# Eight of 416 columns of a sorted table are written row by row by SyncE, the rest by GpSimd

**Profiler page.** One profiled execution on the slowest core, in us unless ns is written; L12 is line 12 of the kernel. 1 busy time (PEld: TensorE's weight loads), 2 busy tenths in 40 slices (PEclk: granted clock), 3 DMA queues, 4 the chain that ended last, 5 costly groups with the idle time before them and its releaser, 6 DMA issues.

```text
span 1221.0 us, 20835 instructions
## 1 busy us (share of the span) xinstructions
PE 599.7 (49%) x5439; PEld 489.1 (40%) x5439; DVE 737.8 (60%) x2964; ACT 349.9 (29%) x1391; POOL 871.7 (71%) x872
## 2 busy tenths in 40 slices
PE   0233121210000000001588888888888888889783
PEld 0010000000000000001577777777777777778672
DVE  8865233233131322100498898989989898898766
ACT  1122121211000000000154444445454454454342
POOL 3777777777777777776777777777777777777401
PEclk9999999999999999999798888878889788797765
DMA  9302101101000000003966666656656566666600
GB/s 305 101 11 57 34 19 37 46 10 46 10 10 10 11 10 11 10 11 94 326 167 173 167 172 165 173 160 180 171 154 180 152 167 173 172 167 166 90 2 26
DMA packets 105328, 126.52 MB, mean 104 GB/s; under 512 B 21294, under 2 KB 88716, under 8 KB 103802
## 3 DMA queue, kind: packets, MB, share of 16 engines
q1 hardware_dynamic: 70490, 69.82, 19.3%
q0 software_dynamic: 34432, 52.44, 17.7%
q10 hardware_dynamic: 288, 2.93, 0.6%
HBM read 107.55 MB, written 17.55 MB: 102 GB/s over the span
## 4 chain that ended last, share of the span: by engine, by line
POOL 70%; issue 22%; DVE 3%; PE 2%; DMA 1%; ACT 0%; POOLq 0%; DVEq 0%; ACTq 0%; SPq 0%
POOL got L438 36%; POOL sorted_rows L424 34%; PE psum L742 1%; DMA got<-dst_table,entries 1%; DVE picked L829 1%; PE psum L798 0%; DVE mix L1206 0%; PE psum L793 0%; DVE mix L1211 0%; DVE mix L1203 0%; DVE mix L1208 0%; ACT gate_n L622 0%; DMA entries<-sorted_rows 0%; DMA src_i<-in_src_dram 0%; PE psum L718 0%
## 5 line engine op out<-in xcount | busy, mean ns | idle before, releaser
L438 POOL DMA_INDIRECT got<-dst_table,entries x440 | 443.9, 1009 | 138.6 <-issue 133.8
L424 POOL DMA_INDIRECT sorted_rows<-pay,addr x416 | 415.8, 1000 | 144.4 <-issue 126.5
L698 PE MATMUL psum<-window,onehot_T 125*128 125x144 bf16 x1320 | 185.8, 259 | 34.1 <-DVE hidden L1021 23.7
L679 PE MATMUL psum<-ident_b,onehot 128*126 128x128 bf16 x440 | 53.6, 255 | 290.3 <-DVE onehot L1011 290.3
L701 PE MATMUL psum<-edge_w,feat_T 100*128 100x144 bf16 x1320 | 186.2, 259 | 0.0
L679 PEld LDWEIGHTS psum<-ident_b,onehot 128*126 128x126 bf16 x440 | 42.4, 165 | 296.5 <-DVE onehot L1011 291.8
L742 PE MATMUL psum<-scaled,onehot_f 128*125 128x65 f32 x880 | 134.7, 308 | 37.9 <-DVE acc L1108 35.5
L875 DVE TENSOR_TENSOR edge_rest<-edges,pay 128x256 f32<-128x256 f32 (+2 forms) x27 | 11.2, 413 | 226.5 <-ACT pay L465 226.5
L1021 DVE TENSOR_TENSOR hidden<-psum,got 128x288 f32<-128x288 f32 x220 | 99.4, 452 | 77.2 <-DMA got<-dst_table,entries 57.0
L742 PEld LDWEIGHTS psum<-scaled,onehot_f 128*125 128x125 f32 x880 | 124.3, 221 | 43.5 <-DVE acc L1108 40.7
L698 PEld LDWEIGHTS psum<-window,onehot_T 125*128 125x128 bf16 x1320 | 117.3, 115 | 41.4 <-issue 26.6
(11 more groups left out here) (187 smaller groups left out, 944.6 us busy)
## 6 DMA issues: line engine op xcount, KB each, us to landing
window<-src_table SPq DMA_DIRECT2D x440, 108.0 KB
got<-dst_table,entries POOLq DMA_INDIRECT x440
sorted_rows<-pay,addr POOLq DMA_INDIRECT x416, 2.1
entries<-sorted_rows SPq DMA_DIRECT2D x4, 1352.0 KB, 10.8
sorted_rows<-pad_rows SPq DMA_DIRECT2D x2, 1430.0 KB, 12.8
sorted_rows<-pad_rows ACTq DMA_DIRECT2D x2, 1430.0 KB, 14.1
src_table<-tab_split SPq DMA_DIRECT2D x5, 540.0 KB
dst_table<-tab_dst SPq DMA_DIRECT2D x5, 507.8 KB
```

The source lines that it names most:

```text
L424: g.indirect_dma_start(sorted_rows, bass.IndirectOffsetOnAxis(ap=addr[0:lanes, CUTS[c] + k:CUTS[c] + k + 1], axis=0), pay[s][0:lanes, k, : ...
L438: g.indirect_dma_start(got[s][:, k, :], None, dst_table, bass.IndirectOffsetOnAxis(ap=entries[:, i * OCT + k, C_DST:C_DST + 1].bitcast(U32 ...
L679: t.transpose(onehot_ps[q][:, k % QUAD, :], onehot[i % TURNED][:, k, :], ident_b[:, :])
L698: t.matmul(o, onehot_T[i % TURNED][0:LO, k, :], window[par][0:LO, k, part * H1:(part + 1) * H1], start=(part == 0), stop=False)
```

**Starting point.**

- time, median of 3 runs: 1222.88 us (1220.75 to 1223.86)
- profiled execution, its own time: 1222.76 us
- its span: 1221.0 us
- GpSimd busy: 871.7 us (71% of the span)
- VectorE busy: 737.8 us (60%)
- TensorE matmuls busy: 599.7 us (49%)
- ScalarE busy: 349.9 us (29%)
- 416 scatters of the first stage: 415.8 us busy, 144.4 us idle before them
- 440 gathers of the second stage: 443.9 us busy, 138.6 us idle before them
- chain that ended last: GpSimd 70%, issue 22%

**Reference program.**

```python
N_NODES, N_EDGES, D, ED = 3125, 53125, 64, 16        # src, dst: (53125,) node numbers
h0 = jnp.maximum(_layernorm(x, axis=-1), 0.0)

lin_x = h0 @ W_lin.T + b_lin
feat = jnp.concatenate([h0[src], edge_weights, h0[dst]], axis=1)
h = jax.nn.relu(feat @ W_att1.T + b_att1)
scores = (h @ W_att2.T + b_att2)[:, 0]
m = jax.ops.segment_max(scores, src, num_segments=num_nodes)
e = jnp.exp(scores - m[src])
denom = jax.ops.segment_sum(e, src, num_segments=num_nodes)
alpha = e / denom[src]
msg = jax.ops.segment_sum(alpha[:, None] * lin_x[dst], src, num_segments=num_nodes)
gi = h0 @ W_ih.T + b_ih
gh = msg @ W_hh.T + b_hh                              # then a GRU cell: r, z, n
new_h = (1.0 - z) * n + z * msg
out = x + jnp.where(deg[:, None] > 0, new_h, h0)
```

**Patch.** Eight chunks (3, 6, 9, ... 24) are "helped". GpSimd leaves out the last column of each. For that column VectorE writes the 128 row numbers once more as floats (`lane_at`), TensorE turns them into one row of PSUM, VectorE copies that to 16-bit integers on one partition (`lanes_at`), and SyncE loads them into registers, sixteen at a time, and writes each of the 128 rows with a DMA of its own. The payload buffer is filled again when both the scatters and these rows have landed; all helped chunks use buffer 0. In SyncE's order one helped chunk stands ahead of each of the five pairs of table stores, and three stand behind them. TensorE makes the node tables chunk by chunk instead of in one loop, so that the turns lie between.

```diff
@@ -7,6 +7,7 @@
 BF16 = mybir.dt.bfloat16
 I32 = mybir.dt.int32
 U32 = mybir.dt.uint32
+U16 = mybir.dt.uint16
 ALU = mybir.AluOpType
 ACT = mybir.ActivationFunctionType
 AX = mybir.AxisListType
@@ -26,6 +27,8 @@
 CHUNKS = len(CUTS) - 1
 TWOS = (HI + 1) // 2
 ODD = 512.0
+HELPED = tuple(range(3, CHUNKS - 2, 3))
+AT_ONCE = 16
 QUAD = 4
 OCT = 8
 TILES = 440
@@ -162,6 +165,8 @@
         place_t = eb("place_t", [P, SPAN])
         place_u = eb("place_u", [P, SPAN])
         addr = eb("addr", [P, COLS], U32)
+        lane_at = eb("lane_at", [P, 1])
+        lanes_at = [eb(f"lanes_at{par}", [1, P], U16) for par in range(2)]
         pay = [eb(f"pay{s}", [P, SPAN, PAY], I32) for s in range(PAYS)]
         edge_rest = eb("edge_rest", [P, SPAN, ED])
         mean = eb("mean", [LO, HI])
@@ -240,6 +245,9 @@
         addr_ready, edge_high, edge_rest_ready, edge_mid, pay_ready = sems(
             "addr_ready", "edge_high", "edge_rest_ready", "edge_mid", "pay_ready")
         scattered = sems(*[f"scattered{s}" for s in range(PAYS)])
+        helped = sems(*[f"helped{s}" for s in range(PAYS)])
+        lane_at_ready, lanes_ps, lanes_at_ready, lanes_read = sems(
+            "lane_at_ready", "lanes_ps", "lanes_at_ready", "lanes_read")
         var_ready, std_ready, h_ready = sems("var_ready", "std_ready", "h_ready")
         hcT_made, hcT_ready, tab_made, tab_kept, tab_rest_ready, tab_mid, tab_split_ready, tables_out = sems(
             "hcT_made", "hcT_ready", "tab_made", "tab_kept", "tab_rest_ready", "tab_mid", "tab_split_ready",
@@ -275,6 +283,7 @@
         tot_T_at = banks[1][0:HI, 32:33]
         upto_at = banks[1][0:HI, 40:41]
         diff_at = banks[1][0:HI, 48:49]
+        lanes_ps_at = banks[1][0:1, 64:64 + P]
         wide_at = banks[0][0:AUG, 64:64 + GI]
         end_at = banks[6][:, 0:TILES]
         owner_at = banks[7][:, 0:TILES]
@@ -313,8 +322,14 @@
         def piece_of(tile):
             return next(n for n in range(1 + PIECES) if tile < entry_piece(n).stop)
 
+        def own_columns(c):
+            return size(c) - 1 if c in HELPED else size(c)
+
         def scatters(s, c):
-            return 16 * sum(size(k) for k in range(c) if k % PAYS == s)
+            return 16 * sum(own_columns(k) for k in range(c) if k % PAYS == s)
+
+        def row_writes(s, c):
+            return 16 * P * sum(1 for k in HELPED if k < c and k % PAYS == s)
 
         def unit(u):
             return slice(u * UNIT, min(HI, (u + 1) * UNIT))
@@ -366,16 +381,41 @@
 
             src_table_v = src_table.rearrange("(c p) f -> p c f", c=PAIR_BASE)
             dst_table_v = dst_table.rearrange("(p c) f -> p c f", c=HI)
+            def write_lanes(c):
+                s, j = c % PAYS, HELPED.index(c)
+                sp.wait_ge(lanes_at_ready, j + 1)
+                sp.wait_ge(pay_ready, c + 1)
+                for a in range(0, P, AT_ONCE):
+                    loads, at = nc.values_load_multi_w_load_instructions(
+                        lanes_at[j % 2][0:1, a:a + AT_ONCE], engines=[mybir.EngineType.SP], min_val=0,
+                        max_val=TILES * P - 1,
+                        skip_runtime_bounds_check_because="ranks of edges in a table that holds every rank")
+                    if a + AT_ONCE == P:
+                        loads[-1].then_inc(lanes_read, 1)
+                    for p in range(AT_ONCE):
+                        sp.dma_start(sorted_rows[bass.ds(at[p], 1), :], pay[s][a + p:a + p + 1, size(c) - 1, :]
+                                     ).then_inc(helped[s], 16)
+
+            def last_chunk_of(column):
+                return COLUMNS_AT + column // 2
+
+            helped_yet = 0
             for c in range(0, HI, TAB_OUT):
+                while helped_yet < len(HELPED) and HELPED[helped_yet] <= last_chunk_of(c + TAB_OUT - 1):
+                    write_lanes(HELPED[helped_yet])
+                    helped_yet += 1
                 sp.wait_ge(tab_split_ready, c + TAB_OUT)
                 sp.dma_start(src_table_v[:, c:c + TAB_OUT, :],
                              tab_split[:, c:c + TAB_OUT, :, :].rearrange("p c s f -> p c (s f)")
                              ).then_inc(tables_out, 16)
                 sp.dma_start(dst_table_v[:, c:c + TAB_OUT, :], tab_dst[:, c:c + TAB_OUT, :]
                              ).then_inc(tables_out, 16)
+            for c in HELPED[helped_yet:]:
+                write_lanes(c)
             sp.wait_ge(tables_out, TABLES_OUT)
             sp.wait_ge(maps_ready, 1)
             for s in range(PAYS):
+                sp.wait_ge(helped[s], row_writes(s, CHUNKS))
                 sp.wait_ge(scattered[s], scatters(s, CHUNKS))
 
             def load_entries(n):
@@ -419,7 +459,7 @@
                 s = c % PAYS
                 pool.wait_ge(pay_ready, c + 1)
                 pool.nop(nofuse=True)
-                for k in range(size(c)):
+                for k in range(own_columns(c)):
                     lanes = SPARE if CUTS[c] + k == FULL else P
                     g.indirect_dma_start(
                         sorted_rows,
@@ -460,6 +500,8 @@
                 s = c % PAYS
                 if c >= PAYS:
                     act.wait_ge(scattered[s], scatters(s, c))
+                if row_writes(s, c):
+                    act.wait_ge(helped[s], row_writes(s, c))
                 act.wait_ge(edges_in[edge_piece(c)], 16)
                 n = size(c)
                 s_.activation(parts_of(pay[s])[:, 0:n, 0, :], edges[:, span(c), :], ACT.Copy
@@ -654,8 +696,14 @@
             t.matmul(end_at, diff_T[:, :], past[:, :], start=True, stop=True)
             t.matmul(owner_at, ones[0:HI, :], past[:, :], start=True, stop=True).then_inc(maps_ps, 1)
 
-            pe.wait_ge(h_ready, 1)
-            for k in range(HI):
+            def turn_lanes(c):
+                j = HELPED.index(c)
+                pe.wait_ge(lane_at_ready, j + 1)
+                pe.wait_ge(lanes_at_ready, j)
+                pe.nop(nofuse=True)
+                t.matmul(lanes_ps_at, lane_at[:, :], ident, start=True, stop=True).then_inc(lanes_ps, 1)
+
+            def make_column(k):
                 pe.wait_ge(hcT_ready, max(0, k - 1))
                 pe.nop(nofuse=True)
                 t.transpose(hcT_ps[k % 2], h[:, k, :], ident[0:LO, 0:LO]).then_inc(hcT_made, 1)
@@ -666,6 +714,13 @@
                 pe.nop(nofuse=True)
                 w1 = wp[0:AUG, LAYOUT["w1"][0]:LAYOUT["wih"][1]]
                 t.matmul(tab_ps[k % 2], hcT[k % 2][:, :], w1, start=True, stop=True).then_inc(tab_made, 1)
+
+            pe.wait_ge(h_ready, 1)
+            for c in range(CHUNKS):
+                if c in HELPED:
+                    turn_lanes(c)
+                for k in columns_of(c):
+                    make_column(k)
 
             entries_v = entries[:, :, :].rearrange("p t w -> p (t w)")
 
@@ -866,6 +921,18 @@
                                                in1=place[:, 0:n], op0=ALU.mult, op1=ALU.add))
                 v.scalar_tensor_tensor(out=addr[:, span(c)], in0=place_u[:, 0:n], scalar=float(TILES),
                                        in1=place_t[:, 0:n], op0=ALU.mult, op1=ALU.add).then_inc(addr_ready, 1)
+                if c in HELPED:
+                    dve.wait_ge(lanes_ps, HELPED.index(c))
+                    v.scalar_tensor_tensor(out=lane_at[:, :], in0=place_u[:, n - 1:n], scalar=float(TILES),
+                                           in1=place_t[:, n - 1:n], op0=ALU.mult, op1=ALU.add
+                                           ).then_inc(lane_at_ready, 1)
+
+            def keep_lanes(c):
+                j = HELPED.index(c)
+                if j >= 2:
+                    dve.wait_ge(lanes_read, j - 1)
+                dve.wait_ge(lanes_ps, j + 1)
+                v.tensor_copy(lanes_at[j % 2][:, :], lanes_ps_at).then_inc(lanes_at_ready, 1)
 
             def split_edges(c):
                 s, n = c % PAYS, size(c)
@@ -985,12 +1052,15 @@
                     find_ends()
                     split_weights()
                     map_tiles()
+                if c in HELPED:
+                    keep_lanes(c)
                 split_columns(columns_of(c))
 
             dve.wait_ge(hcT_made, HI)
             dve.wait_ge(tab_kept, HI)
             st.link(v.tensor_tensor(h[:, :, :], h[:, :, :], xs[:, :, :], ALU.add))
             for s in range(PAYS):
+                dve.wait_ge(helped[s], row_writes(s, CHUNKS))
                 dve.wait_ge(scattered[s], scatters(s, CHUNKS))
             dve.wait_ge(tables_out, TABLES_OUT)
             for s in range(TURNED):
```

**Outcome.** New time over old: 1.1545, so slower.

The kernel after takes 1412.48 us (median of 4 runs, 1409.89 to 1414.75), beside 1221.82 us before on the same chip: a ratio of 1.1545, 95% interval 1.1515 to 1.1575. It is 191 us slower.

What follows compares the result with a forecast made beforehand. GpSimd's scatters bind until about 567 us; then SyncE, at 78 us a helped chunk, paces the scatter stage to 730 us, 163 us later. 1223 + 163 = 1386 us, stated as 1380, range 1290 to 1540.

Steps and rivals of the forecast that it cites:

- GpSimd's scatters bound the kernel up to 567 us: Scatter stage: GpSimd sends one indirect DMA per column, 1.292 us each, and binds until about 567 us.
- eight columns are worth 10.3 us: GpSimd's path: eight columns fewer at 1.292 us each save 10.3 us, if nothing else starts to bind.
- SyncE takes over as the pacer: Scatter stage: SyncE's 78 us a helped chunk exceeds GpSimd's 61 us for the three chunks between.
- The rows: SyncE's row transfers: 128 in a helped chunk take about 68 us, 1024 in all.
- the window load: SyncE's register-addressed load, taken as nearest to a row transfer: 0.53 us each, 0.333 of it the DMA instruction.
- The loads: SyncE's eight batches of register loads in a helped chunk: 10 us taken, between 2 and 34 us.
- The refill: Between helped chunks on buffer 0: landing, semaphores and refill cost about 5 us a cycle.
- 730 forecast: Scatter stage end: 69 + 8 x 78 + 7 x 5 + 2 = 730 us instead of 567 us.
- The stages behind: Stages after the scatter stage: they keep their length.
- The other side: Helped chunk under about 56 us on SyncE: GpSimd stays pacer, 1213 us; chance of faster 0.10.

Runs made afterwards that it cites:

- that kernel: The kernel after with registers loaded sixteen, eight, four or one number at a time, in 16-bit or 32-bit form by chunk: 1464.90 us in one run beside 1223.89.

**Why the prediction was right, and where its sizes were off.**

The forecast was 1380 us (1290 to 1540), slower with 0.88; measured were 1412.48 us, beside 1221.82 us before.

**The main cause.** SyncE needs 85 to 88 us for each helped chunk, refill included, one after the other, and GpSimd only about 61 us for the three chunks between two helped ones. Eight of them from 66.6 us on end at 758 us, where the scatter stage used to end at 567 us. That this serial time sets the end is shown four times. With the registers loaded once instead of eight times a chunk, all 1024 transfers kept, the kernel took 1224.33 us (beside 1225.47). With 32-bit lane numbers alone it took 1265.10 us (beside 1222.83), and the scatter stage ended 149.6 us earlier for 147 us of loads saved. With the helped column in a buffer of its own, so that GpSimd never waits for SyncE, it still took 1409.83 us (beside 1225.47), and GpSimd waited 199.5 us at the end instead. With four helped chunks instead of eight it took 1245.64 us (beside 1225.47): 20 us lost and not half of 190.

**What bounds the stage, and the new pacer.** The prediction said that GpSimd's scatters bound the kernel up to 567 us, that eight columns are worth 10.3 us, and that SyncE takes over as the pacer. All three held: with the row transfers left out, which left no register load to run either, the stage ended 10.7 us earlier (556.07 instead of 566.72), and in the kernel after GpSimd waited 194.2 us for payloads, 17.9 us of it as before.

**The rows, mis-sized.** 128 rows were put at 68 us, by the window load of 0.53 us. They took 128 x 0.407 = 52 us. The DMA instruction for one row was 0.224 us where that for a window of 125 rows was 0.333, and the address took 0.037 us of register work instead of some 0.075.

**The loads, mis-sized.** They were put at 10 us a chunk, inside a stated span of 2 to 34 us whose upper end came from sixteen single loads. They took 8 x 3.53 = 28 us, although each batch was one instruction. The cause lies in the type: a load of sixteen 16-bit numbers took 3.53 us and one of sixteen 32-bit numbers 1.24 us. Of the 191 us lost, about 147 belong to that. The Trainium skill, "Runtime: NRT & Kernel Launch", section "Instruction fetch mechanics", gives about 200 ns per register for a load of registers from HBM, even in bulk; the 16-bit numbers here, loaded from SBUF, agree with 0.20 us each, the 32-bit ones at 0.057 us don't.

**The cycle around them.** The refill was put at 5 us and took 3.1. Left out was what the table stores do: the register load behind a pair of them didn't end until 8.2 to 8.6 us after their issue, so a cycle with stores took 87.8 us where one without takes 84.8, five times. The sum again, with measured terms (a chunk's loads and rows are 81.7 us): 66.6 + 5 x 87.8 + 3 x 81.7 + 2 x 3.1 + 1 = 758 us, against 730 forecast and 758.4 measured. The two large errors (rows 16 us a chunk too dear, loads 18 us too cheap) nearly cancelled over the eight chunks, 128 us against 144. That was luck, and it is why the time came out 32 us low and not some 150. The stages behind kept their length as forecast: 652.3 us instead of 654.3.

**The other side.** The prediction said that a helped chunk under about 56 us would keep nearly all of the 10.3 us. No run had exactly that. With 56.5 to 60 us of SyncE's work a chunk, 60 to 63 us with the refill (registers loaded once), the kernel came out level with before, not faster: GpSimd waited 1.8 us more than in the kernel without the rows and loads, and its 408 scatters took 9.8 us more (417.4 against 407.6 us). So being level with GpSimd isn't enough. Slack was: with helped chunks 9, 15 and 21 only, GpSimd had no new wait, and the kernel took 1218.83 us beside 1223.89.

**What to carry to other kernels.**

Before work is moved off a bound engine in small pieces, price the whole loop of the engine that gets it: issue, address, register loads and all, times the number of pieces, against the time between two uses of the buffer that it holds. Price each instruction in the form that will be used; a load of sixteen numbers as one instruction isn't the price of one, and its type can be a factor of nearly three. When the helper falls behind, it doesn't help to free the buffer: its total has to fit, with slack, and three helped chunks placed where there is room gave a gain of 5 us where eight gave a loss of 191 us. Look in the trace, too, whether an instruction that an experiment is meant to keep still ran.

**What the runs showed of the hardware.**

- A register load on SyncE of 16-bit integers took 1.11, 1.91 and 3.53 us for four, eight and sixteen numbers; of 32-bit integers 0.56, 0.78 and 1.24 us. One alone took 0.48 us (16-bit) and 0.50 us (32-bit) in that kernel, between DMAs of one row, and 0.27 us in the kernel before.
- A DMA of one row at a register's address took 0.224 us on SyncE, one of 125 rows 0.333 us; back to back, address included, 0.407 us against 0.53 us.
- A load of sixteen 16-bit numbers behind two table stores ended 8.2 to 8.9 us after the stores' issue in three kernels, whether it began 0.1 or 2.0 us after them; with 32-bit numbers it ended 5.2 to 5.9 us after. Both are 4 to 5.4 us more than the load takes by itself (3.5 and 1.2 us). What held it isn't shown.
- A scatter of GpSimd that started while VectorE was in its scan of the positions took 0.77 us plus what was left of the scan: 1.14 us with 0.36 left, 1.41 with 0.64, 1.62 with 0.85. The usual time is 0.97 us. The mean was 1021 to 1023 ns in the kernels where a refill was tied to rows every third chunk, and 999 to 1009 ns in the others. The Trainium skill, "SBUF — State Buffer", section "Who interferes with whom", says that VectorE instructions with two SBUF inputs contend with GpSimd's reads of SBUF, through a shared port; the overlap in the timeline agrees with that. No run took VectorE's work away, and why the scatters fall on it at a worse moment when the refill waits for rows stays open.
